# Four graph layers on one core: source look-ups split over two phases, one addition moved to TensorE, scaled unit matrices formed on ScalarE

## The chip, the core and the metric

The kernel runs on one core of a Trainium2 chip. Its engines are TensorE (PE in the profile; PEld is its weight load), VectorE (DVE), ScalarE (ACT), GpSimd (POOL) and the queue of SyncE (SP), which issues the plain transfers. GpSimd issues all indirect transfers here: gathers and scatters of one row for each of 128 partitions. The metric is device time in microseconds, lower is better.

## The reference, cut to what matters

50,000 nodes with 256 features, 25,000 edges sorted by target. Four layers, each added to its input and normalised:

```python
x = _layernorm(x + _L0_gnn_ref(x, edge_index, W, b))                    # GraphSAGE: mean of neighbours, relu, unit length
x = _layernorm(x + _L1_gnn_ref(x, edge_attr_64, W, A, src, dst))        # attention over edges
x = _layernorm(x + _L2_gnn_ref(x, edge_index, edge_weight, ...))        # two graph convolutions, then x @ Wp.T + bp
x = _layernorm(x + _L3_gnn_ref(x, edge_index, W1, ..., W2, ...))        # two GAT layers with 4 heads, elu after each
# a graph convolution, self loops included:
msg = h[row] * norm[:, None]            # norm = dis[row] * ew * dis[col]; for the self loop it is dis[col] ** 2
out = segment_sum(msg, col) + b
# elu: max(x, 0) + min(exp(x), 1) - 1
```

## The kernel before, in words

The kernel renumbers the nodes. Those that are the target of an edge or fill a hole come first ("lo", 198 tiles of 128 rows), the others ("hi", 198 tiles) have no incoming edge and need no neighbour. All work runs over 99 pairs of tiles. The program is a row of phases. Each phase has its own instruction streams and semaphores, and it ends with a barrier of all engines. Inside a phase `in_turn` writes each engine's order out: a stage with an even lag, or with lag and kind of its own, comes in every second round; within a round a plain stage function issues its instructions when its turn in the list comes, and a function with `yield` issues them piece by piece afterwards. An engine is in order, so what stands behind a waiting instruction waits too. The loop body covers 18 rounds, which is 9 pairs.

The phases that the change touches, with their place in the trace:

- **Node order** (`node_order`, up to 1423 us). GpSimd first looks up the nodes that fill holes: one indirect transfer for each of 198 tiles, 99 of them (`LEAD`) before anything else. Then it gathers the rows of the hi nodes for `HiSage` (two transfers a pair), with one further hole look-up behind each pair. Then it scatters the table `t_code` (198 transfers), looks up `lastpos` (2), and looks up the position of every edge's source, `srcpos` (198). Beside this VectorE and TensorE sort (until 352 us), then all engines but GpSimd run `HiSage`, and after it `HiConvolutions`, both over the hi nodes. The next phase begins when both sides are through.
- **GraphSAGE over the lo nodes** (`sage_phase`, 1423 to 2038 us). GpSimd issues four gathers a pair: two of source rows (`rows`) and two of own rows (`xlo`), into rings of 9 pairs. It does not need `srcpos`; the edge scores of the next phase are the first to need it.
- **First convolution over the lo nodes** (`first_gcn_phase`, about 2920 to 3475 us). For a pair, VectorE forms `own`, the unit matrix scaled by `dis2` of the tile (the self loop), and `hot`, the matrix that adds the edges' rows. TensorE's `sums` multiplies the gathered rows by `hot` and the own rows by `own` into `pa`; ScalarE copies `pa` to `aT` (`copies_a`); VectorE mends the tile borders (`carries`); TensorE multiplies by the weights (`products_a`); VectorE adds the bias (`biases`); ScalarE `relus`; VectorE `ys` and statistics; ScalarE `stds` and `outs`.
- **First GAT layer** (`first_gat_phase`, 4620 to 5272 us), with the last layer of the hi nodes beside it (`HiLastGat`). For the hi nodes ScalarE forms `exhi` (exp) and `abovehi` (relu), and VectorE joins them with the residual `x3hi` in two instructions of 512 columns. The last GAT layer, over the lo nodes, already adds the residual and the relu part on TensorE, by products with the unit matrix (`bases`).

Of the kernel before, what the change touches and what calls it, by code (L numbers as in the profile page):

```python
# [46 lines left out]
NCHUNK = ETILES // CHUNK  # L47

# [573 lines left out]

def node_order(nc, a, g):

    LEAD = 99
    PARTS, PERBANK = 3, 50
    with Phase(nc) as ph:
# [30 lines left out]
        with nc.Block() as block:  # L658
# [11 lines left out]
            @block.gpsimd  # L670
            def _(pool):
                pool.iota(iotaq[:], [[1, NQ]], base=0, channel_multiplier=0, allow_small_or_imprecise_dtypes=True).then_inc(bases, 1)
                pool.iota(natural[:], [[P, NQ]], base=0, channel_multiplier=1, allow_small_or_imprecise_dtypes=True).then_inc(bases, 1)
                pool.iota(lopos[:], [[1, ETILES]], base=0, channel_multiplier=NQ).then_inc(bases, 1)
                pool.wait_ge(ranked, 1)
                pool.wait_ge(written, 16)

                def hole(t):
                    pool.indirect_dma_start(g["nodelo"][:, t:t + 1], None, g["holes"],  # L679
                                            bass.IndirectOffsetOnAxis(rankx[:, t:t + 1], 0), bounds_check=LO - 1,  # L680
                                            oob_is_err=False).then_inc(held, 16)
                for t in range(LEAD):
                    hole(t)
                pool.wait_ge(asked, 3)
                for m in range(PAIRS):
                    sage.gather(pool, m)
                    hole(LEAD + m)
                pool.wait_ge(held, ETILES * 16)
                pool.wait_ge(traced, 16)
                pool.wait_ge(bases, 3)  # L690
                for t in range(ETILES):
                    pool.indirect_dma_start(g["code"], bass.IndirectOffsetOnAxis(g["nodelo"][:, t:t + 1], 0), lopos[:, t:t + 1], None,  # L692
                                            bounds_check=N - 1, oob_is_err=False).then_inc(scattered, 16)
                pool.wait_ge(scattered, ETILES * 16)
                for h in range(2):
                    pool.indirect_dma_start(g["lastpos"][:, h:h + 1], None, g["code"],
                                            bass.IndirectOffsetOnAxis(g["lastnode"][:, h:h + 1], 0), bounds_check=N - 1,
                                            oob_is_err=False).then_inc(srced, 16)
                for t in range(ETILES):
                    pool.indirect_dma_start(g["srcpos"][:, t:t + 1], None, g["code"],  # L700
                                            bass.IndirectOffsetOnAxis(g["src"][:, t:t + 1], 0), bounds_check=N - 1,
                                            oob_is_err=False).then_inc(srced, 16)
                pool.wait_ge(srced, (ETILES + 2) * 16)
# [908 lines left out]
class HiLastGat:  # L1612


    def __init__(self, ph, g):
# [9 lines left out]
        self.exped, self.lifted, self.added, self.made = (ph.sem(n + "_hi") for n in ("exped", "lifted", "added", "made"))  # L1625
# [11 lines left out]
    def on_sync(self, sp):  # L1637
        def loads(t):
            need(sp, self.exped, t, back=self.R)
            load(sp, self.ps, self.p, self.loaded, t, ETILES)  # L1640
            need(sp, self.added, t, back=self.R)
            load(sp, self.x3s, self.x3, self.in_x3, t, ETILES)
        return [(0, 1, loads)]

    def on_scalar(self, act):
# [14 lines left out]
        return [(12, 1, outs), (5, 1, stds), (2, 1, elus)]  # L1660

    def on_vector(self, dve, steps):
        R, stat = self.R, self.stat

        def ys(t):
            s, r = t.slot(R), t.slot(self.RG)
            need(dve, self.exped, t)
            dve.scalar_tensor_tensor(self.ex[s][:], self.ex[s][:], 1.0, self.above[s][:], ALU.min, ALU.add).then_inc(self.lifted, 1)
            yield
            need(dve, self.lifted, t)  # L1670
            landed(dve, self.in_x3, t, 16)
            need(dve, self.made, t, back=self.RG)
            dve.scalar_tensor_tensor(self.y[r][:], self.ex[s][:], -1.0, self.x3[s][:], ALU.add, ALU.add).then_inc(self.added, 1)
# [7 lines left out]
        return [(7, 1, weights), (3, 1, ys)]  # L1681
# [21 lines left out]
def sage_phase(nc, a, g):  # L1703
# [4 lines left out]
    with Phase(nc) as ph:  # L1708
# [16 lines left out]
                                "normed", "added", "made", "marked"))  # L1725
        x1s, marks = tiled(g["x1"], NQ), tiled(g["marks"], NQ)
        with nc.Block() as block:
            @block.gpsimd
            def _(pool):
                pool.wait_ge(zeroed, 1)  # L1730
                for m in range(PAIRS):
# [6 lines left out]
                    gathers(pool, xlo[s], x, g["nodelo"], m, got_x[s])  # L1738

# [590 lines left out]
def first_gcn_phase(nc, g):  # L2330

    RG, R = 9, 3
    with Phase(nc) as ph:
# [11 lines left out]
            ph.sem(n + "_lo") for n in ("hotted", "summed", "turned_a", "carry_done", "product", "biased", "rectified", "added", "made"))  # L2345
        xzs, z7s, y6s = (tiled(g[k], NQ) for k in ("xz", "z7", "y6"))
        with nc.Block() as block:
# [23 lines left out]
            def _(pe):  # L2371
                def sums(t):
# [3 lines left out]
                    need(pe, hotted, t)  # L2376
                    need(pe, turned_a, t, back=1)
# [15 lines left out]
            def _(act):  # L2393
# [5 lines left out]

                def relus(t):  # L2400
# [15 lines left out]
                in_turn(act, [(2, 0, copies_a), (6, 0, relus), (8, 0, stds), (10, 0, outs)])  # L2416

            @block.vector
            def _(dve):
# [6 lines left out]
                def hots(t):  # L2426
                    s = t.slot(R)
                    need(dve, summed, t, back=R)
                    for j in range(GT):
                        dve.tensor_scalar(own[s][:, j, :], g["ident"][:], g["dis2"][:, t.tile(j)], None, ALU.mult)  # L2430
# [270 lines left out]
def first_gat_phase(nc, g):  # L2701
# [3 lines left out]
    with Phase(nc) as ph:  # L2705
# [30 lines left out]
        with nc.Block() as block:  # L2736
# [29 lines left out]
            def _(pe):  # L2766
# [24 lines left out]
                in_turn(pe, [(6, 0, transposes), (8, 0, products), (1, 0, sums)])  # L2791
# [251 lines left out]
```

## Time and profile before

| | |
|---|---|
| three timed runs | 6177.63, 6188.65, 6192.43 us; median 6188.65 us |
| the profiled execution | 6192.48 us, its span 6190.8 us |
| busy, share of the span | PE 4553.6 us (74%), DVE 4729.3 (76%), ACT 3154.2 (51%), POOL 3394.6 (55%) |
| granted clock of TensorE, mean | 0.884 of full speed |

Busy shares of the whole span say little here, since the phases have different bounds and a barrier stands between them. A transfer "on POOL" is the time in which GpSimd writes its descriptors; about 0.3 us lie between two of them. PE's matmuls in 32 bits show as two instructions each.

### The profile page before, as it was taken

How to read it: one execution, taken by the hardware profiler on the slowest of the kernel's cores; microseconds unless marked ns; L12 is line 12 of the kernel's file. 1: busy time of each engine (PE TensorE's matmuls, PEld its weight loads, DVE VectorE, ACT ScalarE, POOL GpSimd, SP SyncE). 2: the span in 40 equal slices, each digit the busy share in tenths (PEclk: the TensorE clock that was granted, in tenths of full speed). 3: DMA queues.
4: the chain of work that ended last, by engine and by line, in shares of the span. 5: the costliest groups of instructions: out<-in, count | busy, mean ns of one | idle time of the engine just before them, and what ended most of it. 6: DMA issues, size and time to landing. Idle time of an engine off the chain costs nothing. (4 is left out here: it accounts for less than half of the span.)

```text
span 6190.8 us, 108855 instructions
## 1 busy us (share of the span) xinstructions
PE 4553.6 (74%) x23950; PEld 3633.1 (59%) x23950; DVE 4729.3 (76%) x16303; ACT 3154.2 (51%) x6743; POOL 3394.6 (55%) x3190
## 2 busy tenths in 40 slices
PE   1528769977999699697777799996958888005776
PEld 1214447865777588576666688885745555004665
DVE  6927767866888688797988788887569998208887
ACT  0008866754666355255444455553738888003555
POOL 0277777776775660264433322223747775764776
PEclk6869989988999899799999899998979999557887
DMA  3005679633443677376666566665848887204665
GB/s 67 1 11 193 197 148 161 177 125 103 142 142 116 202 245 241 124 250 207 197 186 192 186 211 208 207 204 156 224 132 251 252 252 218 59 3 130 190 192 160
DMA packets 695304, 1030.99 MB, mean 167 GB/s; under 512 B 233289, under 2 KB 293147, under 8 KB 694974
## 3 DMA queue, kind: packets, MB, share of 16 engines
q1 hardware_dynamic: 561662, 766.68, 40.4%
q0 software_dynamic: 133312, 261.08, 15.8%
q14 instruction: 266, 2.18, 0.1%
q8 instruction: 64, 1.05, 0.1%
HBM read 608.15 MB, written 420.58 MB: 166 GB/s over the span
## 5 line engine op out<-in xcount | busy, mean ns | idle before, releaser
L989 POOL DMA_INDIRECT rows<-t_p,srcpos x396 | 436.2, 1102 | 256.4 <-POOLq L140 136.2
L989 POOL DMA_INDIRECT rows<-t_z,srcpos x198 | 200.9, 1015 | 542.9 <-PE pa L2542 437.0
L1957 POOL DMA_INDIRECT got<-t_scores,srcpos x396 | 420.7, 1062 | 127.5 <-issue 127.5
L989 POOL DMA_INDIRECT rows<-t_x,srcpos x198 | 197.8, 999 | 376.3 <-POOLq L140 276.3
L989 POOL DMA_INDIRECT rows<-t_xz,srcpos x198 | 199.8, 1009 | 337.5 <-PE pa L2382 257.9
L679 POOL DMA_INDIRECT nodelo<-t_holes,rankx x198 | 249.9, 1262 | 189.8 <-DMA t_holes<-holesT 129.8
L1032 DVE SCALAR_TENSOR_TENSOR aT<-aT,wside 128x2 f32<-128x2 f32 x1584 | 275.5, 216 | 45.4 <-ACT aT L1792 9.7
L1631 POOL DMA_INDIRECT out_dram<-ohi,order x198 | 217.3, 1098 | 144.0 <-ACT ohi L1608 92.9
L974 PE MATMUL bank<-ident,xs 128*128 128x128 f32 x792 | 127.1, 284 | 214.3 <-DMA xs<-in_x_dram,order 176.5
L982 PE MATMUL po<-w6T,aT 128*128 128x256 f32 x792 | 206.8, 406 | 77.2 <-DVE aT L1032 77.1
L2902 POOL DMA_INDIRECT out_dram<-o,nodelo x198 | 214.8, 1085 | 82.5 <-issue 52.0
L989 POOL DMA_INDIRECT rows<-in_x_dram,src x198 | 213.5, 1078 | 78.9 <-issue 58.5
L2789 PE MATMUL po<-g2w,vT 128*128 128x264 f32 x792 | 256.4, 451 | 0.0
L2943 PE MATMUL base<-x,ident 128*128 128x256 f32 x396 | 157.2, 485 | 130.5 <-ACT above L2955 127.4
L700 POOL DMA_INDIRECT srcpos<-t_code,src x198 | 217.6, 1099 | 63.2 <-issue 63.2
L692 POOL DMA_INDIRECT t_code<-lopos,nodelo x198 | 209.2, 1057 | 71.5 <-issue 68.8
L974 PEld LDWEIGHTS bank<-ident,xs 128*128 128x128 f32 x792 | 92.6, 143 | 264.4 <-DMA xs<-in_x_dram,order 204.4
L989 POOL DMA_INDIRECT xlo<-in_x_dram,nodelo x198 | 204.2, 1031 | 73.8 <-issue 61.1
L1122 ACT ACTIVATE xTs<-bank 128x512 f32<-128x512 f32 x99 | 56.9, 575 | 362.5 <-PE bank L974 362.5
L1957 POOL DMA_INDIRECT got<-t_marks,srcpos x198 | 201.9, 1020 | 64.2 <-issue 64.2
L989 POOL DMA_INDIRECT xs<-in_x_dram,order x198 | 198.8, 1004 | 60.4 <-issue 57.3
L1780 PE MATMUL po<-w,xT 128*128 128x256 f32 x792 | 229.0, 412 | 0.0
(592 smaller groups left out, 16518.0 us busy)
## 6 DMA issues: line engine op xcount, KB each, us to landing
t_x<-x SPq DMA_DIRECT2D x198, 256.0 KB
t_p<-p SPq DMA_DIRECT2D x198, 256.0 KB
phi<-t_p SPq DMA_DIRECT2D x198, 256.0 KB, 3.3
plo<-t_p SPq DMA_DIRECT2D x198, 256.0 KB
t_x<-x1s SPq DMA_DIRECT2D x99, 256.0 KB
t_xz<-x1s SPq DMA_DIRECT2D x99, 256.0 KB
xs<-t_x SPq DMA_DIRECT2D x99, 256.0 KB
t_z<-zhi SPq DMA_DIRECT2D x99, 256.0 KB
```

The costliest lines, as they stand in the source:

```text
L679: pool.indirect_dma_start(g["nodelo"][:, t:t + 1], None, g["holes"], bass.IndirectOffsetOnAxis(rankx[:, t:t + 1], 0), bounds_check=LO - 1, ...
L692: pool.indirect_dma_start(g["code"], bass.IndirectOffsetOnAxis(g["nodelo"][:, t:t + 1], 0), lopos[:, t:t + 1], None, bounds_check=N - 1, o ...
L700: pool.indirect_dma_start(g["srcpos"][:, t:t + 1], None, g["code"], bass.IndirectOffsetOnAxis(g["src"][:, t:t + 1], 0), bounds_check=N - 1 ...
L974: last = pe.transpose(bank[:, c, j, :], x[:, j, c * P:(c + 1) * P], ident[:])
L982: ins = pe.matmul(bank[:, j, 0:hi - lo], xT[:, c, j, :], w[:, c, lo:hi], start=first and c == 0, stop=(c == 1))
L989: pool.indirect_dma_start(out[:, j, :], None, table, bass.IndirectOffsetOnAxis(idx[:, m * GT + j:m * GT + j + 1], 0), bounds_check=table.s ...
L1032: last = dve.scalar_tensor_tensor(aT[:, :, j, c:c + 1], p[:, :, c:c + 1], w[:, turn.tile(j), side], aT[:, :, j, c:c + 1], ALU.mult, ALU.add)
L1631: pool.indirect_dma_start(self.g["out"], bass.IndirectOffsetOnAxis(self.g["order"][:, ETILES + m * GT + j:ETILES + m * GT + j + 1], 0), se ...
L1780: last = pe.matmul(po[:, j, :], part[s][:, c, j, :], g["w0"][:, 2 * k + c, :], start=False, stop=(k == 1 and c == 1))
L1957: pool.indirect_dma_start(got[:, t, :], None, src, bass.IndirectOffsetOnAxis(g["srcpos"][:, t:t + 1], 0), bounds_check=P * NQ - 1, oob_is_ ...
L2789: last = pe.matmul(po[:, j, 0:CW], vT[t.slot(R)][:, c, j, :], g["g2w"][:, c, :], start=False, stop=(c == 1))
L2902: pool.indirect_dma_start(g["out"], bass.IndirectOffsetOnAxis(g["nodelo"][:, m * GT + j:m * GT + j + 1], 0), o[m % RG][:, j, :], None, bou ...
```

## The change

It has three parts.

1. **Look-ups.** `LEAD` goes from 99 to 16, so 83 hole look-ups move from ahead of `HiSage`'s gathers to behind them. Of the 198 source look-ups, 60 (`EARLY`) stay in node order and 138 move into `sage_phase`, one or two behind the four gathers of each pair.
2. **Last layer of the hi nodes**, in the first GAT layer. VectorE's two additions become one, which reads PSUM. TensorE adds `x3hi` and `abovehi` there by four products with the unit matrix (three new banks of PSUM, `basehi`). Stages after it stand one round later.
3. **First convolution.** ScalarE forms the two matrices `own` of a pair, as the last stage of its round; TensorE's `sums` waits for it (`owned`). VectorE forms only `hot`.

```diff
-    LEAD = 99
+    LEAD = 16
@@ node_order, GpSimd
                 for m in range(PAIRS):
                     sage.gather(pool, m)
                     hole(LEAD + m)
+                for t in range(LEAD + PAIRS, ETILES):
+                    hole(t)
...
-                for t in range(ETILES):
-                    pool.indirect_dma_start(g["srcpos"][:, t:t + 1], None, g["code"],
-                                            bass.IndirectOffsetOnAxis(g["src"][:, t:t + 1], 0), bounds_check=N - 1,
-                                            oob_is_err=False).then_inc(srced, 16)
-                pool.wait_ge(srced, (ETILES + 2) * 16)
+                for t in range(EARLY):
+                    source_place(pool, g, t, srced)
+                pool.wait_ge(srced, (EARLY + 2) * 16)
@@ sage_phase, GpSimd
                     gathers(pool, xlo[s], x, g["nodelo"], m, got_x[s])
+                    for t in range(EARLY + m * (ETILES - EARLY) // PAIRS, EARLY + (m + 1) * (ETILES - EARLY) // PAIRS):
+                        source_place(pool, g, t, srced)
+                pool.wait_ge(srced, (ETILES - EARLY) * 16)
@@ HiLastGat
+    def on_tensor(self, pe):
+        ident = self.g["ident"]
+
+        def bases(t):
+            s = t.slot(self.R)
+            need(pe, self.exped, t)
+            landed(pe, self.in_x3, t, 16)
+            need(pe, self.added, t, back=self.R)
+            for j in range(GT):
+                pe.matmul(self.base[s][:, j, :], ident[:], self.x3[s][:, j, :], start=True, stop=False)
+                last = pe.matmul(self.base[s][:, j, :], ident[:], self.above[s][:, j, :], start=False, stop=True)
+            last.then_inc(self.laid, 1)
+        return [(3, 1, bases)]
@@ HiLastGat, VectorE
-            need(dve, self.exped, t)
-            dve.scalar_tensor_tensor(self.ex[s][:], self.ex[s][:], 1.0, self.above[s][:], ALU.min, ALU.add).then_inc(self.lifted, 1)
-            yield
-            need(dve, self.lifted, t)
-            landed(dve, self.in_x3, t, 16)
+            need(dve, self.laid, t)
             need(dve, self.made, t, back=self.RG)
-            dve.scalar_tensor_tensor(self.y[r][:], self.ex[s][:], -1.0, self.x3[s][:], ALU.add, ALU.add).then_inc(self.added, 1)
+            dve.scalar_tensor_tensor(self.y[r][:], self.ex[s][:], 1.0, self.base[s][:], ALU.min, ALU.add).then_inc(self.added, 1)
@@ first_gcn_phase
+                    need(pe, owned, t)
...
+                def owns(t):
+                    s = t.slot(R)
+                    need(act, summed, t, back=R)
+                    for j in range(GT):
+                        last = act.activation(own[s][:, j, :], g["ident"][:], ACT.Copy, scale=g["dis2"][:, t.tile(j)])
+                    last.then_inc(owned, 1)
...
-                in_turn(act, [(2, 0, copies_a), (6, 0, relus), (8, 0, stds), (10, 0, outs)])
+                in_turn(act, [(2, 0, copies_a), (6, 0, relus), (8, 0, stds), (10, 0, outs), (0, 0, owns)])
...
-                        dve.tensor_scalar(own[s][:, j, :], g["ident"][:], g["dis2"][:, t.tile(j)], None, ALU.mult)
```

The order on GpSimd from the end of node order into GraphSAGE, before (`t_code` is the table of positions, `rows` and `xlo` the gathers of GraphSAGE):

```order
L679 DMA nodelo<-t_holes,rankx 128x1
L692 DMA t_code<-lopos,nodelo 50688x1 x198
L696 DMA lastpos<-t_code,lastnode 99x1 x2
L700 DMA srcpos<-t_code,src 128x1 x198
L658 UNCONDITIONAL_BRANCH
L139 ISA
L1728 UNCONDITIONAL_BRANCH
L989 DMA rows_4<-in_x_dram,src 128x256 x2
L989 DMA xlo_4<-in_x_dram,nodelo 128x256 x2
```

The same place on GpSimd after the change:

```order
L687 DMA nodelo<-t_holes,rankx 128x1 x84
L702 DMA t_code<-lopos,nodelo 50688x1 x198
L706 DMA lastpos<-t_code,lastnode 99x1 x2
L627 DMA srcpos<-t_code,src 128x1 x60
L666 UNCONDITIONAL_BRANCH
L141 ISA
L1748 UNCONDITIONAL_BRANCH
L997 DMA rows_4<-in_x_dram,src 128x256 x2
L997 DMA xlo_4<-in_x_dram,nodelo 128x256 x2
L627 DMA srcpos<-t_code,src 128x1
```

In `nodelo` 84 look-ups stand ahead of the scatter where one stood, 60 source look-ups remain of 198, and each pair of GraphSAGE has one or two behind its four gathers.

The order on ScalarE in the loop of the first convolution, after the change (before, the same five rows without `own`):

```order
L2429 ACTIVATE own_8<-ident,dis 128x128 x2
L2423 ACTIVATE aT_8<-pa 128x512
L2436 ACTIVATE r_8<-t_8 128x512
L2441 ACTIVATE std_lo_8<-mv_lo_8,eps 128x2
L1030 ACTIVATE z_8<-y_8,coef_lo_8 128x256 x2
```

`own` for pair t stands behind `z` of pair t-5 and ahead of `aT` of pair t, which is the copy of the sum that needs this `own`.

The order on TensorE in the loop of the first GAT layer, one pair, after the change (`basehi` is new, the other rows are those of before):

```order
L1663 MATMUL basehi_11<-x3hi_11,ident 128x256
L1664 MATMUL basehi_11<-abovehi_11,ident 128x256
L1663 MATMUL basehi_11<-x3hi_11,ident 128x256
L1664 MATMUL basehi_11<-abovehi_11,ident 128x256
L2804 MATMUL pg<-rows_11,hot_11 128x256
L2805 MATMUL pg<-aself,hot_11 128x4
L2804 MATMUL pg<-rows_11,hot_11 128x256
L2805 MATMUL pg<-aself,hot_11 128x4
L982 MATMUL pv<-ident,v_11 128x128 x4
L2818 MATMUL po<-b,ones 128x264
L2820 MATMUL po<-g2w,vT_11 128x264 x2
```

The four products stand between the last product with `g2w` and the sums of the next pair.

## Rows read from the trace of the kernel before

**Rows 1.** Busy time in four stretches: node order twice, GraphSAGE, first GAT

```profile
885.00:1117.00 232.00, 210.63 (x1119) 179.28 (x1117) 181.49 (x556) 159.93 (x323) 173.52 (x164) 0.99 0.95 151
1140.00:1320.00 180.00, 180.00 (x998) 158.81 (x998) 163.78 (x499) 144.31 (x291) 139.67 (x123) 1.00 0.53 183
1500.00:1840.00 340.00, 329.20 (x1742) 262.15 (x1741) 292.66 (x1446) 234.21 (x637) 264.06 (x250) 0.99 0.49 143
4680.00:5240.00 560.00, 451.18 (x1964) 311.79 (x1964) 536.23 (x1403) 466.66 (x805) 387.29 (x344) 0.93 0.82 249
```

**Rows 2.** GpSimd's transfers by tile, node order: ns min/median/max, first and last start

```profile
L679 POOL DMA_INDIRECT nodelo<-t_holes,rankx x22: 999/3062/4084, 268.0 to 339.7; - x22
...
L989 POOL DMA_INDIRECT xs<-in_x_dram,order x198: 994/998/1262, 441.8 to 834.9; - x198
...
L692 POOL DMA_INDIRECT t_code<-lopos,nodelo x198: 981/982/1442, 839.8 to 1116.9; - x198
...
L700 POOL DMA_INDIRECT srcpos<-t_code,src x198: 992/997/1449, 1131.4 to 1410.9; - x198
```

**Rows 3.** Timeline where node order ends: start, us, engine, line, operation

```profile
1351.78 0.69 DVE L1355 TENSOR_TENSOR t<-t,yhi 128x512 f32<-128x512 f32 x1 [0.69 <-ACT t L1309]
...
1422.75 0.07 DVE L1827 MEMSET sc<- 128x16 f32 x1 [70.27 <-PEq L140]
...
1430.73 1.00 POOL L989 DMA_INDIRECT rows<-in_x_dram,src  x1 [18.87 <-DVE rows L1831]
```

**Rows 4.** Timeline where GraphSAGE ends

```profile
2021.47 0.26 PE L1777 MATMUL po<-b,ones 3*128 3x256 bf16 x1 [0.78 <-ACT relu L1803]
...
2038.33 1.05 POOL L1954 DMA_INDIRECT lasts<-t_marks,lastpos  x1 [56.11 <-POOLq L140]
```

**Rows 5.** Timeline of one pair in the first convolution

```profile
3186.59 0.60 ACT L2398 ACTIVATE aT<-pa 128x512 f32<-128x512 f32 x1 [1.77 <-PE pa L2382]
...
3187.45 1.99 PE L982 MATMUL po<-w6T,aT 128*128 128x256 f32 x8 [0.90 <-DVE aT L1032]
...
3188.38 0.29 DVE L2430 TENSOR_SCALAR own<-ident,dis 128x128 f32<-128x128 f32 x1
...
3188.49 0.29 ACT L2409 ACTIVATE std_lo<-mv_lo,eps 128x2 f32<-128x2 f32 x1 [0.79 <-DVE mv_lo L1007]
...
3188.69 1.08 ACT L1022 ACTIVATE z<-y,coef_lo 128x256 f32<-128x256 f32 x2
...
3189.43 0.49 PE L2381 MATMUL pa<-hot,rows 128*128 128x128 f32 x2
...
3189.48 0.69 DVE L2451 TENSOR_TENSOR t<-po,add 128x512 f32<-128x512 f32 x1
...
3191.52 0.60 ACT L2398 ACTIVATE aT<-pa 128x512 f32<-128x512 f32 x1 [1.75 <-PE pa L2382]
...
3192.01 0.62 ACT L2404 ACTIVATE r<-t 128x512 f32<-128x512 f32 x1
```

**Rows 6.** Timeline of ScalarE in the second convolution

```profile
3702.62 0.90 ACT L2583 ACTIVATE own<-zin,dis 128x256 f32<-128x256 f32 x2
```

**Rows 7.** Timeline of the first GAT layer

```profile
4906.18 0.65 DVE L1668 SCALAR_TENSOR_TENSOR exhi<-exhi,abovehi 128x512 f32<-128x512 f32 x1
...
4917.24 0.63 PE L974 MATMUL pv<-ident,v 128*128 128x128 f32 x4
...
4917.80 0.28 PE L2787 MATMUL po<-b,ones 3*128 3x264 bf16 x1
...
4919.10 0.28 PE L2787 MATMUL po<-b,ones 3*128 3x264 bf16 x1
```

**Rows 8.** Timeline of TensorE in the last GAT layer

```profile
5922.48 0.69 PE L2943 MATMUL base<-x,ident 128*128 128x256 f32 x2 [1.49 <-ACT above L2955]
...
5924.33 0.67 PE L2932 MATMUL pg<-rows,hot 128*128 128x256 f32 x2
...
5925.49 0.28 PE L2933 MATMUL pg<-aself,hot 128*128 x2
```

More of the change, by code:

```diff
@@ L47 @@
 NCHUNK = ETILES // CHUNK
+EARLY = 60
 def build(nc, a, out):
@@ L620, in _, with source_place @@
                 link(last_)
+def source_place(pool, g, t, sem):
+    pool.indirect_dma_start(g["srcpos"][:, t:t + 1], None, g["code"], bass.IndirectOffsetOnAxis(g["src"][:, t:t + 1], 0),
+                            bounds_check=N - 1, oob_is_err=False).then_inc(sem, 16)
 def node_order(nc, a, g):
-    LEAD = 99
+    LEAD = 16
     PARTS, PERBANK = 3, 50
@@ L1624, in __init__ @@
         self.scattered = ph.ring("scattered", RG)
-        self.exped, self.lifted, self.added, self.made = (ph.sem(n + "_hi") for n in ("exped", "lifted", "added", "made"))
+        self.exped, self.laid, self.added, self.made = (ph.sem(n + "_hi") for n in ("exped", "laid", "added", "made"))
+        self.base = [ph.ps(f"basehi{s}", row) for s in range(R)]
         self.ps, self.x3s = tiled(g["p2"], NQ), tiled(g["x3"], NQ)
@@ L1640, in loads @@
             load(sp, self.ps, self.p, self.loaded, t, ETILES)
-            need(sp, self.added, t, back=self.R)
+            need(sp, self.laid, t, back=self.R)
             load(sp, self.x3s, self.x3, self.in_x3, t, ETILES)
         return [(0, 1, loads)]
+    def on_tensor(self, pe):
[10 more added lines that the diff above has]
+        return [(3, 1, bases)]
     def on_scalar(self, act):
@@ L1659, in outs @@
             self.stat.scaled(act, self.o[t.slot(self.RG)], self.y[t.slot(self.RG)], t).then_inc(self.made, 1)
-        return [(12, 1, outs), (5, 1, stds), (2, 1, elus)]
+        return [(13, 1, outs), (6, 1, stds), (2, 1, elus)]
     def on_vector(self, dve, steps):
@@ L1680, in weights @@
             yield from stat.weights(dve, steps, t)
-        return [(7, 1, weights), (3, 1, ys)]
+        return [(8, 1, weights), (4, 1, ys)]
 class Alone:
@@ L1725, in sage_phase @@
                                 "normed", "added", "made", "marked"))
+        srced = ph.sem("srced")
         x1s, marks = tiled(g["x1"], NQ), tiled(g["marks"], NQ)
@@ L2345, in first_gcn_phase @@
             ph.sem(n + "_lo") for n in ("hotted", "summed", "turned_a", "carry_done", "product", "biased", "rectified", "added", "made"))
+        owned = ph.sem("owned")
         xzs, z7s, y6s = (tiled(g[k], NQ) for k in ("xz", "z7", "y6"))
@@ L2790, in products @@
                     last.then_inc(product, 1)
-                in_turn(pe, [(6, 0, transposes), (8, 0, products), (1, 0, sums)])
+                in_turn(pe, [(6, 0, transposes), (8, 0, products), (1, 0, sums)] + hi.on_tensor(pe))
             @block.scalar
```

## The prediction

> **What bounds the kernel now.** The page's busy shares come first: no engine is above 76% of the span, because phases with different bounds follow one another. So each of the three parts is read in its own stretch. The windows [rows 1] print, after the stretch's bounds and length, the busy time of PE, PEld, DVE, ACT and POOL with their instructions, then granted clock, DMA share and GB/s. The reader is to see four things. In node order (first two rows) the 24 TensorE matmuls of a pair give the pace of the hi layers: 1119/24 = 46.6 pairs in 232 us, 4.98 us a pair, while the scatter of `t_code` runs, and 998/24 = 41.6 in 180, 4.33 us a pair, later. In GraphSAGE TensorE is busy 329 of 340 us, so it is the bound, and GpSimd has 25% idle. In the first GAT layer VectorE is busy 536 of 560 us, TensorE 451 at a clock of 0.93: VectorE is the bound.
>
> Next the tiles of GpSimd [rows 2]: its transfers follow one another without a break from the first hole look-up to `srcpos`, and the `xs` gathers go on to 834.9, so the first hi layer is paced by GpSimd. Then the end of node order [rows 3]: the last VectorE instruction of the hi side ends at 1352.5, the last `srcpos` at about 1412, and the next phase opens at 1422.75. So GpSimd ends this phase, by 60 us. [Rows 4] give the end of GraphSAGE.
>
> Last, one pair of the first convolution [rows 5]. A pair takes 3191.52 - 3186.59 = 4.93 us (ScalarE's `aT` twice). VectorE's `t` starts at 3189.48, as TensorE's product ends (3187.45 + 1.99 = 3189.44), and this product started once VectorE had mended `aT` (its releaser). Carries, products, `t`, carries is a loop with no `own` in it: while the product lasts, VectorE has time for `own` and `hot`.
>
> **Part 1, the look-ups.** Before, 99 hole look-ups precede the gathers. Beside VectorE's sort a slot takes (339.7 - 268.0)/21 = 3.41 us, afterwards, hole and gathers mixed, (834.9 - 441.8)/296 = 1.328 us [rows 2]. With 16 ahead, the first `xs` gather is at 268.0 + 16 x 3.41 = 323, five more slots are slow, and the last gather of 297 slots ends at 339.7 + (313 - 22) x 1.328 = 726, 110 us sooner than at 836. The 83 holes left over take 83 x 1.33 = 110, so the scatter starts at about 840 as before. The convolutions of the hi nodes begin about 110 earlier, near 775 for 885, but the scatter now lies beside more of their pairs. Before: 52.4 pairs remain at 1117, x 4.33 = 227, end 1344. After: 15.0 pairs in the 65 us up to 840, 277/4.98 = 55.6 beside the scatter, the last 28.4 x 4.33 = 123, end 1240. That is 104 us less, so the last VectorE instruction ends at 1248.5. GpSimd ends its 60 `srcpos` at 1131.4 + 60 x 1.41 = 1216 ((1410.9 - 1131.4)/197 gives 1.42), no longer last. Closing a phase cost at most 1422.75 - 1411.9 = 10.9 us; I take 6. Eight us then lie between the first memset and the first gather [rows 3]: first gather of GraphSAGE at 1262.5 for 1430.73, 168 us less.
>
> In GraphSAGE each pair now has 4 + 138/99 = 5.39 transfers. The window gives 340/250 = 1.36 us for one, which is an upper end, since GpSimd waited for TensorE there; (0.998 + 0.30) = 1.30 us is the lower end. I take 1.348, between node order's 1.328 and 1.36: 534 x 1.348 = 720 us (694 to 726). TensorE needed 2021.47 - 1430.73 = 591 us for the 99 pairs, 5.97 each, against 7.27 now: GpSimd becomes the bound of this phase. Behind it the tail of 2038.33 - 2021.47 = 16.9 stays, +1 for the last look-ups: the next phase opens at 1262.5 + 720 + 18 = 2000 for 2038.3. **Part 1: -38 us**, from -64 (1.30 each) to -15 (1.36 each is -32, and 17 more if a fifth of the gain at the front fails to come).
>
> Why not more: of 168 us gained at the front, 130 are given back, since 138 transfers moved from a place where only GpSimd worked to one where they outweigh TensorE.
>
> **Part 2, `own` on ScalarE.** VectorE loses two instructions of 0.20 to 0.29 us, but these lay in the shadow of the product. Nothing is gained as long as the product sets `t`. What is new is a chain: `sums` waits for `own`, which stands last on ScalarE behind `z`, and `aT` of the same pair waits for `sums`. From rows 5 the loop is: start of `sums` to `aT` 3191.52 - 3189.43 = 2.09; `aT` 0.49; `r` 0.51 (issue to issue); `std` 0.20; two `z` 1.00; two `own`; 0.06 to the next `sums`. Together 4.35 plus two `own`. The trace has no 128x128 form on ScalarE here: two of 128x256 take 0.90 [rows 6], the upper end; twice VectorE's 0.28 = 0.56 is the lower. I take 0.70, nearer the lower by size. 5.05 against 4.93 to 4.95: +0.10 x 99 = **+10 us** (0 at 0.56 and a little slack, +30 at 0.90). A gain isn't excluded: if `t` waited for VectorE's own queue in many pairs, 0.2 to 0.58 x 99 = 20 to 58 would come back.
>
> The Trainium skill ("ScalarE: Activation LUTs", section "What ACT_TABLE_LOAD costs") gives an ACTIVATE 186 ns + 0.833 per column, 93 ns more for a pointer operand, and 93 ns of overlap between two: by it, two of 128 columns are about 0.68 us, and the loop 5.03, an estimate. For 256 columns it gives 0.49, and rows 6 agree with 0.90 for two.
>
> **Part 3, last layer of the hi nodes.** VectorE loses one of two 0.65 us instructions [rows 7]: from 560/89.3 = 6.27 us a pair (1964/22 matmul records = 89.3 pairs in the window) to about 5.65. TensorE's pair, at full clock: transposes 0.56 (4917.24 to 4917.80), products 2 x 1.30 (4917.80 to 4919.10), the new bases 5924.33 - 5922.48 = 1.85 [rows 8], sums 5925.49 - 5924.33 + 0.14 = 1.30. Sum 6.31. ScalarE has 466.66/89.3 = 5.2 and GpSimd 387.29/89.3 = 4.3 of busy time, with gaps below 5.7. So TensorE becomes the bound, +0.04 x 99 = **+4 us**. The other bounds are below nothing too: -20 if the bases take two thirds of rows 8, where they may have waited for ScalarE, +50 at the old clock.
>
> **Sum**, against the profiled execution's 6192.5: -38 + 10 + 4 = -24, 6168.5. The profiled execution is 3.8 above the median of the runs, so about **6164 us**. 0.3% is 18.6 us, which is about what a measurement of this kernel can tell from no change: faster is under 6170, slower over 6207.
>
> **The rivals.**
> (a) *Slower: the bases at a clock that stays low.* The granted clock is 0.93 in the first GAT window, with TensorE busy 81%. If it stays there with TensorE as the bound, a pair is 6.31/0.93 = 6.79 us: +52 for +4, and 6213. It decides from about 6.75 us a pair. For it: that clock was granted with 81% busy. Against: where TensorE was 97% busy (GraphSAGE) or 100% (hi convolutions) the clock was 0.99 and 1.00 [rows 1]. 0.16.
> (b) *Part 3 gives VectorE's instruction back.* If the bases overlap and TensorE needs under 5.7, -0.6 x 99 = -59 for +4: 6102. Against: the sum of TensorE's rows. 0.13.
> (c) *The convolution gets faster*, by 20 to 58 us instead of +10, if VectorE's queue was the bound: about 6115. For: VectorE has no idle mark in rows 5. Against: `t` starts 0.04 after the product. 0.06.
> (d) *Look-ups cheaper*, at 1.30 in GraphSAGE: part 1 is -64, time 6138. 0.12.
> (e) *Look-ups are slow beside VectorE.* The holes took 3.06 us (median) beside the sort [rows 2]. If the moved ones meet that in GraphSAGE, 138 x 2.0 = +280, 6440; it decides from 1.42 us a transfer. Against: in GraphSAGE four gathers a pair already ran beside VectorE, 264.06/250 = 1.06 us each. The Trainium skill ("SBUF — State Buffer", section "Who interferes with whom") says that VectorE in its 2-port modes and GpSimd lock each other out of a shared port; the slow hole look-ups agree, no run here shows which of the modes was at work. 0.03.
> (f) *The change does nothing:* the front gain fully returned. It lies at the forecast's upper end and has no chance of its own.
>
> **How the numbers follow.** The forecast has 0.50, its own range 6140 to 6190 (part 1 from -64 to -15, the others a few us around their value). With (b) and (c) 0.19 lies near or below 6115, with (a) and (e) 0.19 above 6207. The range cuts off half of (b), part of (a) and all of (e): 6112 to 6206. Faster than 6170: 0.27 of the forecast's 0.50 and (b), (c), (d): 0.58. Same: the other 0.23 of the forecast and 0.04 of (a). Slower: the rest of (a), and (e): 0.15.
>
> **What would show it.** First `xs` gather near 323, scatter still at about 840, first gather of GraphSAGE near 1262, there 7.3 us a pair with GpSimd never idle and TensorE waiting for gathers; next phase at 2000. In the first convolution 5.05 us a pair and TensorE's `sums` released by `own`; under 4.93 speaks for (c). In the first GAT layer 6.3 us a pair, TensorE near 100% at clock 1.0 and VectorE waiting for `laid`; a clock of 0.93 and 6.8 speak for (a), 5.7 for (b). The prediction is wrong above all if two phases lose at once, or if the 60 us in which GpSimd alone worked at the end of node order don't vanish.

## The result, and the profile after

Four timed runs of the changed kernel gave 6093.74 to 6111.61 us, median 6104.26; the kernel before had 6187.85 beside them. The ratio is 0.9861, 95% interval 0.9849 to 0.9873: **84 us faster**. The forecast was 6164, its range ended at 6112. The sign was right, the size was not.

The profiled execution (span 6102.3 us for 6190.8) tells where the time came from. The first transfer of each phase marks its start. These are the tile groups of GpSimd's gathers (duration min/median/max, then first and last start), before:

```profile
L989 POOL DMA_INDIRECT rows<-t_x,srcpos x198: 992/998/1082, 2583.2 to 2879.9; - x198
...
L989 POOL DMA_INDIRECT rows<-t_xz,srcpos x198: 992/998/1697, 2924.1 to 3417.2; - x198
...
L989 POOL DMA_INDIRECT rows<-t_z,srcpos x198: 992/998/1833, 3488.3 to 4160.9; - x198
```

and after:

```profile
L997 POOL DMA_INDIRECT xs<-in_x_dram,order x198: 994/998/3062, 321.8 to 724.3; - x198
...
L997 POOL DMA_INDIRECT rows<-in_x_dram,src x198: 994/998/1267, 1245.4 to 1952.7; - x198
...
L997 POOL DMA_INDIRECT rows<-t_x,srcpos x198: 992/998/1106, 2526.2 to 2824.1; - x198
...
L997 POOL DMA_INDIRECT rows<-t_xz,srcpos x198: 992/998/1275, 2868.3 to 3357.6; - x198
...
L997 POOL DMA_INDIRECT rows<-t_z,srcpos x198: 992/998/1832, 3422.6 to 4094.9; - x198
...
L997 POOL DMA_INDIRECT rows<-t_p,srcpos x396: 992/1035/1559, 4556.3 to 6059.8; - x198
```

With rows 2 to 4 and the first look-up of scores before the last GAT layer (5280.76 before, 5190.29 after):

| start of | before | after | difference | change in the stretch ahead of it |
|---|---|---|---|---|
| GraphSAGE | 1430.7 | 1245.4 | -185.3 | -185.3 |
| edge scores behind it | 2038.3 | 1981.4 | -56.9 | +128.4 |
| first convolution | 2924.1 | 2868.3 | -55.8 | +1.1 |
| second convolution | 3488.3 | 3422.6 | -65.7 | **-9.9** |
| first GAT layer | 4621.4 | 4556.3 | -65.1 | +0.6 |
| scores of the last GAT layer | 5280.8 | 5190.3 | -90.5 | **-25.4** |
| end of the span | 6190.8 | 6102.3 | -88.5 | +2.0 |

So, by these two executions, part 1 brought 57 us (forecast 38), part 2 brought 10 (forecast: cost 10), part 3 brought 25 (forecast: cost 4). The three terms were 19, 20 and 29 us too pessimistic. The 10 us of part 2 are the least certain: the stretch of the first convolution took 559.0 to 568.1 us in the six kernels of this record that leave it as it was, 554.3 to 559.2 in the three that have part 2 and nothing else altered in it, so by the means (562.5 and 556.7) it is 6.

**Part 1.** The windows of after that answer to [rows 1] (same columns):

```profile
840.00:1117.00 277.00, 263.79 (x1435) 228.31 (x1433) 235.23 (x716) 207.35 (x418) 208.33 (x189) 1.00 0.97 170
...
1300.00:1900.00 600.00, 500.18 (x2495) 380.02 (x2494) 422.25 (x2067) 339.55 (x917) 463.16 (x450) 0.98 0.37 111
...
4615.00:5130.00 515.00, 515.00 (x2568) 407.21 (x2567) 469.47 (x1252) 449.75 (x770) 373.98 (x336) 1.00 0.87 261
```

In GraphSAGE 450 transfers in 600 us are 1.333 each: GpSimd has no gap left, as forecast, and TensorE is down from 97% to 83%. Beside the scatter the hi layers ran 1435/24 = 59.8 pairs in 277 us, 4.63 each. The end of node order, as in [rows 3], and of GraphSAGE, as in [rows 4]:

```profile
1218.77 0.69 DVE L1363 TENSOR_TENSOR t<-t,yhi 128x512 f32<-128x512 f32 x1 [0.69 <-ACT t L1317]
...
1228.41 1.00 POOL L627 DMA_INDIRECT srcpos<-t_code,src  x1 [0.30 <-issue]
...
1237.41 0.07 DVE L1850 MEMSET sc<- 128x16 f32 x1 [17.95 <-PEq L142]
...
1245.38 1.00 POOL L997 DMA_INDIRECT rows<-in_x_dram,src  x1 [15.97 <-DVE rows L1854]
```

```profile
1958.06 1.00 POOL L627 DMA_INDIRECT srcpos<-t_code,src  x1 [0.30 <-issue]
...
1981.42 1.06 POOL L1977 DMA_INDIRECT lasts<-t_marks,lastpos  x1 [22.36 <-issue]
```

The last VectorE instruction of the hi side ends at 1219.5, and GpSimd's last look-up, at 1229.4, closes the phase, by 10 us. The forecast had the hi side at 1248.5 and GpSimd at 1216. GpSimd was late because the scatter of `t_code` ran from 843.1 to 1129.9, for 839.8 to 1116.9 before [rows 2].

**Part 3.** TensorE in the first GAT layer, one pair, answering to [rows 7, 8]:

```profile
4905.63 0.59 PE L2804 MATMUL pg<-rows,hot 128*128 128x256 f32 x2
...
4906.86 0.63 PE L982 MATMUL pv<-ident,v 128*128 128x128 f32 x4
...
4907.42 0.28 PE L2818 MATMUL po<-b,ones 3*128 3x264 bf16 x1
...
4909.93 0.59 PE L1663 MATMUL basehi<-x3hi,ident 128*128 128x256 f32 x2
...
4911.66 0.59 PE L2804 MATMUL pg<-rows,hot 128*128 128x256 f32 x2
```

A pair takes 4911.66 - 4905.63 = 6.03 us. TensorE is busy 515 of 515 us at a granted clock of 1.00 (last window above): it is the bound, as forecast, but with 6.03 instead of 6.31. By its parts: sums 1.23 (forecast 1.30), transposes 0.56 (0.56), products 2.51 (2.60), bases 1.73 (1.85).

The clock does not make this difference. The rows that the forecast took its prices from had the full clock too (granted clock behind the five busy times):

```profile
4917.20:4920.50 3.30, 3.30 (x18) 2.35 (x17) 3.27 (x9) 3.28 (x6) 2.03 (x2) 1.00 0.65 195
5922.40:5925.80 3.40, 3.30 (x16) 2.72 (x16) 3.25 (x10) 2.16 (x4) 2.79 (x3) 1.00 0.75 255
```

It lies in where each row begins and ends. These two rows of the kernel before stand beside those of [rows 7, 8]:

```profile
4920.31 0.59 PE L2773 MATMUL pg<-rows,hot 128*128 128x256 f32 x2
...
5923.01 0.59 PE L2944 MATMUL base<-above,ident 128*128 128x256 f32 x2
```

The first product with `g2w` takes 1.30 us to the start of the next, but the second only 4920.31 - 4919.10 = 1.21 to the start of the sums, so two are 2.51 and not 2 x 1.30. The bases of rows 8 begin behind a wait of 1.49 us: the first two instructions take 0.53 us to the next start, the others 0.44 on average, and 0.43 after the change, where TensorE never waits. The sums of rows 8 are those of the last GAT layer: 0.67 us, 0.51 to the next start; the first layer's own, in an unbroken row (4920.31, and after the change), take 0.59, 0.43 to the next.

### The profile page after: what moved, and what is told of

It reads as the page before. It is cut to its first block and busy times, and to the rows that moved or that the text cites. A ratio compares the mean times of both kernels' runs of the same rounds, so it can differ in the third digit from the quotient of the medians.

```text
span 6102.3 us, 110423 instructions
## 1 busy us (share of the span) xinstructions
PE 4652.6 (76%) x24742; PEld 3751.8 (61%) x24742; DVE 4639.9 (76%) x16006; ACT 3207.4 (53%) x6941; POOL 3387.8 (56%) x3190
## 3 DMA queue, kind: packets, MB, share of 16 engines
q8 instruction: 66, 1.08, 0.1%
## 5 line engine op out<-in xcount | busy, mean ns | idle before, releaser
L2406 PE MATMUL pa<-hot,rows 128*128 128x128 f32 x792 | 167.6, 295 | 157.7 <-ACT own L2429 89.1
L2406 PEld LDWEIGHTS pa<-hot,rows 128*128 128x128 f32 x792 | 126.3, 201 | 194.0 <-issue 141.3
L627 POOL DMA_INDIRECT srcpos<-t_code,src x198 | 205.2, 1036 | 60.3 <-issue 58.5
L2820 PE MATMUL po<-g2w,vT 128*128 128x264 f32 x792 | 229.2, 412 | 0.0
L2627 ACT ACTIVATE xT<-px 128x512 f32<-128x512 f32 x99 | 59.1, 597 | 319.1 <-PE px L982 319.1
L1119 PE MATMUL bank<-w,xTs 128*128 128x256 f32 x792 | 226.6, 409 | 0.0
```

The costliest lines, as they stand in the source:

```text
L1119: last = pe.matmul(self.po[s][:, j, :], self.xT[s][:, c, j, :], g["w0"][:, c, :], start=False, stop=(c == 1))
L2406: pe.matmul(o, rows[r][:, j, cs], hot[s][:, j, :], start=True, stop=False)
L2820: last = pe.matmul(po[:, j, 0:CW], vT[t.slot(R)][:, c, j, :], g["g2w"][:, c, :], start=False, stop=(c == 1))
```

## Experiments

### Each part alone

`p1_lookups` has part 1 alone, `p2_own` part 2, `p3_bases` part 3, each as in the diff above and on the kernel before.

> Part 1 alone, on the kernel before. By the trace of the whole change GraphSAGE's end came 57 us sooner (2038.3 to 1981.4), so 57 us are expected, 6131 in the timed runs, with the first gather of GraphSAGE at 1245 and the next phase at 1981. If part 1 only brings the 38 us of the prediction and the rest of the change's 84 us came from elsewhere, 6150.

Measured 6136.12 us, 55 us faster than the 6191.23 beside it, ratio 0.9915 (0.9896 to 0.9934). GraphSAGE started at 1246.9, the scores at 1982.4: the 57 us are part 1's own.

> Part 2 alone. By the trace of the whole change the first convolution is 10 us shorter (6178): a steady pair grows from 4.95 to 5.02 us, and what makes up for it are the pairs at the turn of VectorE's loop body, every ninth, which cost 16 us for two of them before and 14 after. Rival, the prediction's: 10 us longer (6198), since the steady pairs alone decide. Second rival: the gain needs the other parts, then no difference.

Measured 6187.05, ratio 0.9989 (0.9980 to 0.9998): 4 us less by the medians, 1 to 12 by the interval. The phase took 3486.7 - 2927.5 = 559.2 us for 564.2, which by itself shows nothing (see the spread above). The sign of the first theory, half its size; the prediction's +10 is refuted.

> Part 3 alone. TensorE as the bound at full clock: 6.03 us a pair for 6.21, the first GAT phase 25 us shorter, 6163. The clock granted there 1.00 for 0.93. Rival (a) of the prediction: the clock stays at 0.93, then 6.5 us a pair and 6215.

Measured 6228.61, ratio 1.0052 (1.0036 to 1.0069): **38 us slower** by the medians, and all of it in the first GAT layer (5322.2 - 4623.3 = 698.9 us for 659.4). Both expectations missed. Seven pairs of nine took 6.03 us, as in the whole change. But at each of the eight turns of the loop body one pair took 10 to 12 us and the next 8 to 11. The timeline there:

```profile
4790.66 0.69 DVE L2836 TENSOR_TENSOR rows<-rows,alpha 128x512 f32<-128x512 f32 x1 [4.03 <-issue]
...
4793.04 0.48 DVE L2845 SCALAR_TENSOR_TENSOR ag<-ag,wlane,pg 128x256 f32<-128x256 f32 x1 [1.29 <-issue]
...
4794.26 1.19 PE L2784 MATMUL pg<-rows,hot 128*128 128x256 f32 x2 [3.98 <-DVE ag L2850]
```

with the window behind it:

```profile
4794.00:4798.00 4.00, 3.74 (x13) 3.02 (x13) 3.84 (x12) 1.30 (x3) 1.02 (x1) 0.50 0.29 73
```

VectorE idles 4.03 us with nothing in the profile to wait for, at the first instruction of its loop body, then 1.29 us more a few instructions on. TensorE idles 3.98 us for it, and then runs in 1.19 us what takes 0.59 elsewhere, at a granted clock of 0.50. The profile's row of the queue that carries instructions (packets, MB, share) points to what VectorE waited for. In the kernel before:

```profile
q14 instruction: 266, 2.18, 0.1%
```

and in `p3_bases`:

```profile
q14 instruction: 306, 2.51, 0.1%
```

40 packets more, five for each of eight stalls, of 8.2 KB each (2.51 MB in 306). Packets of this queue start at 4788.48, 4791.18 and 4793.75, within and around the two idle times shown. So the reading is that VectorE's code was fetched again at each turn of the loop; the next run tests it.

### Is it the place of the loop in VectorE's stream?

Part 2 removes 72 instructions of VectorE's compiled stream ahead of the GAT loop (each place where `own` was formed, in the loop and in the turns written out around it), part 3 alone removes none ahead of its phase but 25 in the turns written out ahead of the loop. So the same loop body lies elsewhere in the two kernels. `p3_pad` only moves it:

```diff
 first_gat_phase, VectorE, ahead of the loop
                 dve.wait_ge(zeroed, 1)
+                for _ in range(56):
+                    dve.wait_ge(zeroed, 1)
```

(two such waits become one instruction: 28 instructions).

> Part 3 alone, with 28 empty instructions (waits that are already met) put on VectorE ahead of the loop of the first GAT layer. Alone, part 3 made the kernel 38 us slower, by stalls of 4 to 5 us at the turn of VectorE's loop body, every ninth pair, with the bound of the other pairs at 6.03 us. Theory: whether the turn stalls depends on where the loop lies in VectorE's instruction stream, and the shift brings it back to about the place that it had before part 3. Then the stalls go, the phase takes 634 us for 699, and the kernel 6165. Rival: the stalls come from part 3 itself (TensorE as the bound, its clock), then 6228 as without the shift.

Measured 6166.79, ratio 0.9957 (0.9941 to 0.9974), phase 632.8 us (5256.3 - 4623.5). The stalls are gone, and so are the packets:

```profile
q14 instruction: 266, 2.18, 0.1%
```

28 empty instructions are worth 62 us (6228.6 to 6166.8). The rival (TensorE's clock, or the bound itself) is refuted. Part 3 is worth -25 or +38 us, by the place where its loop happens to lie. In the whole change it was part 2 that moved it, by the count of instructions; parts 2 and 3 without part 1 were not run.

### The turn of the loop in the first convolution

The same stall is in this phase in both kernels, in eight turns. Before (timeline):

```profile
3170.83 0.29 DVE L2430 TENSOR_SCALAR own<-ident,dis 128x128 f32<-128x128 f32 x1 [3.95 <-issue]
...
3173.21 0.63 PE L2381 MATMUL pa<-hot,rows 128*128 128x128 f32 x2
...
3175.85 3.70 PE L982 MATMUL po<-w6T,aT 128*128 128x256 f32 x8 [0.72 <-DVE aT L1032]
```

and the window behind the stall (same columns as rows 1):

```profile
3173.00:3179.50 6.50, 5.78 (x20) 4.81 (x20) 3.77 (x17) 2.40 (x5) 2.00 (x2) 0.51 0.15 35
```

After:

```profile
3113.94 0.60 DVE L2462 TENSOR_SCALAR hot<-iota,slot,normk 128x128 f32<-128x128 f32 x2 [3.63 <-issue]
...
3115.53 0.64 PE L2406 MATMUL pa<-hot,rows 128*128 128x128 f32 x2
...
3118.09 1.93 PE L990 MATMUL po<-w6T,aT 128*128 128x256 f32 x8
```

In the kernel before the stall of 3.95 us is followed by a granted clock of 0.51, and the eight products with the weights fall into it: 3.70 us for 1.99 [rows 5]. After the change the sums (0.64 for 0.39) take the low clock and the products run at 1.93. By the starts of ScalarE's `aT`, the two pairs at this turn took 10.0 + 6.1 us before, and 8.6 + 5.0 after. Over all eight turns the two pairs took 124.5 us before and 110.1 after (1.8 less a turn), the other 82 pairs 407.6 and 414.9 (4.97 and 5.06 each): -14.4 + 7.3 = -7 us, and the rest of the 9.9 lies at the phase's two ends. Both signs hold beyond this pair of executions: the sixteen pairs at the turns took 121.7 to 128.8 us in the six kernels with the old convolution and 110.1 to 113.0 in the three with part 2, the other 82 took 405.1 to 408.1 and 414.9 to 415.4. Why a turn got cheaper is read from the one turn above, not tested. `b_warm` keeps TensorE busy during the stall, in the kernel before:

```diff
 first_gcn_phase, TensorE, sums
+                    if t.off == 0 and not isinstance(t.i, int):
+                        for k in range(14):
+                            pe.matmul(warm[:], g["ident"][:], g["ident"][:], start=True, stop=True)
```

> The kernel before with 14 more products of 128x128 on TensorE (into a bank that nobody reads, 3.1 us) ahead of the first sums of each loop body in the first convolution, where TensorE otherwise idles 3.9 us for VectorE's stall. If the low clock behind that idle time (0.51) is what makes the turn cost 3.70 us for the next products instead of 1.99, the two pairs at a turn take 14.1 us for 16.2, and the phase is 15 to 20 us shorter, 6170. Rival: the clock doesn't matter there, no difference or a few us more.

Measured 6191.11, ratio 0.9998 (0.9988 to 1.0007); the phase took 556.6 us for 564.2. TensorE behind a stall:

```profile
3170.06 3.29 PE L2377 MATMUL warm<-ident 128*128 128x128 f32 x28
...
3175.07 0.39 PE L2385 MATMUL pa<-hot,rows 128*128 128x128 f32 x2
...
3178.49 2.00 PE L982 MATMUL po<-w6T,aT 128*128 128x256 f32 x8 [1.91 <-DVE aT L1032]
```

The products stayed at their fast durations (0.39 and 2.00 us), so the reading of the clock is right, but it was not worth 15 to 20 us: TensorE then waits 1.91 us for VectorE, which is still behind. The sixteen pairs at the turns took 119.0 us, for 124.5 before and 121.7 to 128.8 in all six kernels with this convolution, so 3 to 10 us were gained, by one execution, and the time of the runs shows no difference.

### Where the stall goes and comes

`a_pad` is the whole change with 308 such waits (154 instructions) ahead of the loop of the first convolution.

> The whole change with 154 empty instructions on VectorE ahead of the loop of the first convolution, which moves the three later loops too. If the place in the instruction stream decides over the stalls at the turn of the loop body, they go from the first convolution (about 3.6 us and its aftermath in each of 8 turns, 30 us in all) and from the second, and don't come to the first GAT layer; the empty instructions cost up to 6 us at the phase's start. 6104 becomes 6060 to 6085. Rival: the stall belongs to any loop body of this length, then 6104 to 6110.

Measured 6149.73, ratio 0.9939 (0.9921 to 0.9956): 45 us slower than the whole change. The stalls stayed, with a second one now:

```profile
3131.54 0.60 DVE L2464 TENSOR_SCALAR hot<-iota,slot,normk 128x128 f32<-128x128 f32 x2 [3.33 <-issue]
...
3135.89 0.36 DVE L1040 SCALAR_TENSOR_TENSOR aT<-aT,wside 128x2 f32<-128x2 f32 x2 [1.23 <-issue]
```

The phase took 567.6 us for 554.3, since the empty instructions delay its first pair by 11 us, and the stretch from the second convolution to the first GAT layer, whose loop has moved too, 1159.0 for 1133.7. The second convolution had the larger loss. Its body (398 instructions) stalls at each of its eight turns in every kernel; nine of its pairs took 68.8 us in the whole change, after an idle time of 2.91 us, and 70.9 to 72.8 in `a_pad`, with more and a second one:

```profile
3709.04 0.17 DVE L2728 COPY sc<-po 128x16 f32<-128x16 f32 x1 [3.78 <-issue]
...
3711.32 0.88 DVE L2703 SCALAR_TENSOR_TENSOR z<-x2in,inv,bpw 128x256 f32<-128x256 f32 x2 [1.00 <-issue]
```

With this miss the loops could be set side by side (instructions counted in VectorE's compiled stream, without labels; start modulo 256):

| loop | body | start | stalls |
|---|---|---|---|
| first GAT, before | 294 | 207 | no |
| first GAT, `p3_bases` | 279 | 182 | yes |
| first GAT, `p3_pad` | 279 | 210 | no |
| first GAT, after | 279 | 110 | no |
| first GAT, `a_pad` | 279 | 8 | no |
| first convolution, before | 357 | 49 | yes |
| first convolution, after | 321 | 13 | yes |
| first convolution, `a_pad` | 321 | 167 | yes |

One rule fits all eight: edges every 128 instructions, at about 64 and 192, and a stall where the body lies over three of them. It also fits every other loop of VectorE in all these kernels, counted in the instruction records of their traces: GraphSAGE's body (384) and the second convolution's (398) can't lie over fewer than three, and VectorE stood still for 2.7 us or more at each of their turns; at 181 the second lies over four edges, and that is where `a_pad` lost. The bodies of 52 to 266 instructions never lay over three, and none of them stood still for more than 1.2 us at every turn; nor did the first GAT layer's (279 or 294) in the kernels not listed, where it lay over two. The Trainium skill ("Runtime: NRT & Kernel Launch", section "Instruction fetch mechanics") says that an engine other than TensorE holds two blocks of 256 instructions, and that a taken branch to a place outside of them stalls for a fetch. The stalls agree with its mechanism, but not with its size of a block: for fixed edges every 256, the bodies at 13 and at 167 would need theirs at two different places (13 to 78, and 167 to 232), and the packets counted above are of 8.2 KB. The measurement decides here. `a_fit` is a test on a place not yet seen: 80, 12 and 16 empty instructions ahead of the attention loop, the first convolution's and the first GAT's put the convolution's body at 105.

> The whole change with empty instructions on VectorE at three places (80 ahead of the attention loop, 12 ahead of the first convolution's, 16 ahead of the first GAT layer's). Form of the theory that fits all loops so far: the turn stalls when the loop body touches four blocks of 128 instructions of VectorE's stream. Counted in the compiled stream, the body of the first convolution (321 instructions) starts 0.05 into a 256 in the whole change and 0.65 in the kernel with 154 empty ones, both over three block edges; at 0.41 it lies over two. So the stalls of about 3.6 us in each of 8 turns should go from the first convolution and from it alone: phase 520 to 530 us for 554, kernel 6075 (6065 to 6085). Rival: a body over 300 instructions always stalls, then 6104 to 6112.

Measured 6086.48, ratio 0.9836 (0.9818 to 0.9854), just above its range. The first convolution took 526.4 us (3408.2 - 2881.8), within its own, no stall at a turn is left in it, nearly all of its pairs run at 5.02 to 5.18, and 39 packets are gone against the whole change's 265:

```profile
q14 instruction: 226, 1.85, 0.1%
```

The rival falls. The total is 18 us below the whole change; the phase brought 28, and node order happened to end 12 us later in the profiled execution (GraphSAGE at 1257.0).

### ScalarE's chain

One pair of the first convolution in the whole change, answering to [rows 5]:

```profile
3133.27 1.89 PE L990 MATMUL po<-w6T,aT 128*128 128x256 f32 x8
...
3133.47 0.60 ACT L2423 ACTIVATE aT<-pa 128x512 f32<-128x512 f32 x1 [2.16 <-PE pa L2407]
...
3133.97 0.62 ACT L2436 ACTIVATE r<-t 128x512 f32<-128x512 f32 x1
...
3134.49 0.28 ACT L2441 ACTIVATE std_lo<-mv_lo,eps 128x2 f32<-128x2 f32 x1
...
3134.67 1.08 ACT L1030 ACTIVATE z<-y,coef_lo 128x256 f32<-128x256 f32 x2
...
3135.66 0.68 ACT L2429 ACTIVATE own<-ident,dis 128x128 f32<-128x128 f32 x2
...
3136.43 0.46 PE L2406 MATMUL pa<-hot,rows 128*128 128x128 f32 x2 [1.27 <-issue]
...
3138.49 0.60 ACT L2423 ACTIVATE aT<-pa 128x512 f32<-128x512 f32 x1 [2.16 <-PE pa L2407]
```

3138.49 - 3133.47 = 5.02 us, forecast 5.05. The chain is as drawn: `aT`, `r`, `std`, `z`, `own`, `sums`, `aT`; two `own` cost 0.68 us. `a_own_first` takes `z` out of it:

```diff
-                in_turn(act, [(2, 0, copies_a), (6, 0, relus), (8, 0, stds), (10, 0, outs), (0, 0, owns)])
+                in_turn(act, [(2, 0, copies_a), (6, 0, relus), (8, 0, stds), (0, 0, owns), (10, 0, outs)])
```

> The whole change with ScalarE's own placed ahead of the two z instead of behind them. If the chain from sums over aT, r, std, z, own back to sums sets the steady pair (5.02 us), taking the 1.0 us of z out of it gives the pair back to the loop of carries, products and t, 4.93 to 4.95 us or a little under: 7 us off in 88 steady pairs, 6097. Rival: VectorE is the bound of the steady pair, then nothing changes, 6104.

Measured 6100.84, ratio 0.9860 (0.9841 to 0.9880); the difference to the whole change is within the noise of the runs, but the phase shows it: 547.9 us for 554.3, the 82 pairs away from the turns 406.4 for 414.9, undisturbed ones at 4.95.

> The same with ScalarE's own placed ahead of the two z as well. If the stalls are gone, all pairs of the first convolution run at the loop of carries, products and t, about 4.95 us: 5 to 10 us below the one without this, 6068. If they aren't, 6098.

`best`, both together, measured 6071.57, ratio 0.9810 (0.9793 to 0.9826): it beats both kernels, by 120 and 33 us. The first convolution takes 515.5 us for 564.2 in the kernel before. The eight stalls of the second convolution (2.7 to 3.0 us each) are still in it; a shorter body there was not tried.

### Part 1, half by half

> Of part 1 only the first half: 16 hole look-ups ahead instead of 99, all 198 source look-ups still in node order. The hi convolutions end 130 us sooner, but GpSimd, which has as many transfers in node order as before, still ends the phase at about 1412: no difference, 6190. The prediction's own reading (the phase's end follows GpSimd) says the same; a rival in which the hi side sets the end would give 130 us less.

One execution: 6181.67 us, GraphSAGE at 1427.1 for 1430.7. `LEAD` alone does nothing that can be told from noise: GpSimd still ends node order.

> Of part 1 only the second half: 138 source look-ups moved into GraphSAGE, but 99 hole look-ups still ahead of the gathers. The hi convolutions then end node order at 1352, the first gather of GraphSAGE is at 1368 instead of 1431, but the phase behind it takes 735 us instead of 608: next phase at 2103 for 2038, 65 us slower, 6255. Rival (moving look-ups away from the phase that GpSimd ends is worth what it shortens): 50 us faster.

One execution: 6246.46 us, 54 us slower than the runs beside it. GpSimd's gathers there:

```profile
L997 POOL DMA_INDIRECT rows<-in_x_dram,src x198: 994/1002/1277, 1361.9 to 2070.3; - x198
```

GraphSAGE starts at 1361.9 and its successor at 2099.0, 61 us later than before. So neither half gains, and together they bring 57 us: the second half needs the hi side out of the way at the end of node order, which the first half does.

> The whole change with 150 of the 198 source look-ups left in node order instead of 60. Both phases are bound by GpSimd in the whole change, so where a look-up stands makes no difference as long as GpSimd stays the bound of both: 90 look-ups more in node order make it 118 us longer (GraphSAGE's first gather at 1364 for 1245), 90 fewer in GraphSAGE make that phase 118 us shorter, down to TensorE's 591. 6104, within 8. Rival: the gain grows with the number of look-ups moved, then only a third of the 57 us is left, 6140.

`EARLY = 150` in the whole change: 6105.69, ratio 0.9861 (0.9845 to 0.9878). GraphSAGE starts at 1359.6, 114 us later than with 60, and its scores at 1986.4, 5 us later. What counts is that GpSimd never idles over the two phases; whether 60 or 150 of the look-ups stay in the first doesn't. With all 198 there (`p1_lead_only`) nothing is gained.

## Why the prediction was wrong

- **Node order, the start of the hi side** (forecast 110 us earlier, and 168 us at GraphSAGE). Gathers: right, 321.8 to 724.3 for 323 to 726. But the convolutions' first product came 880.1 - 753.6 = 127 us sooner, not 110, and the first GraphSAGE gather 185. TensorE's first instruction of them, before and after:

```profile
880.09 1.11 PE L974 MATMUL bank<-ident,xs 128*128 128x128 f32 x4 [34.09 <-DMA xs<-t_x]
```

```profile
753.57 1.12 PE L982 MATMUL bank<-ident,xs 128*128 128x128 f32 x4 [18.32 <-DMA xs<-t_x]
```

  Before, this first load lay beside the scatter; after, the change-over lies ahead of the scatter. The wait before was 15.8 us longer: 6.1 us were idle times of VectorE by "issue" in the last pairs of the first hi layer (1.11, 1.08 and 3.91), 6.3 lie between its last store and the load (865.32 to 874.30 before, 748.09 to 750.79 after), 3.0 between the load and the product. That the scatter slowed the transfers is argued from the timeline, not tested. With 4.63 us a pair beside the scatter instead of 4.98, the hi side ended 29 us before its forecast (1219.5 for 1248.5), and of that 17 reached GraphSAGE, since GpSimd then closed the phase. The steps that failed are "near 775 for 885" and "277/4.98".
- **GraphSAGE, 720 us and the tail**: right, GpSimd the bound at 1.333 us a transfer. The sum of 736 us (1981.4 - 1245.4) for 738 is partly luck: the transfers took 714 for 720 and the tail 22 for 18.
- **Part 2, +10 us.** The step "+0.10 x 99" failed. 0.10 was nearly right (0.07 to 0.09 measured), but the 99 pairs were not all alike: eight turns of the loop body, which the prediction didn't price, got 1.8 us cheaper each and more than paid for it. "Nothing is gained as long as the product sets `t`" holds for steady pairs only.
- **Part 3, +4 us.** The bound was named rightly, its size was not. The step that failed is the sum of TensorE's rows, "Sum 6.31": "at full clock" was right (granted clock 1.00 in both places), but "products 2 x 1.30" took the first product for both (2.51), the bases' 1.85 was read behind a wait (1.73 in an unbroken row), and the sums' 1.30 in another layer (1.23 in this one). 6.03 for 6.31, hence (6.03 - 6.27) x 99 = -24, measured -25.4. The lower bound of this term, -20, came close by luck: bases at two thirds of 1.85 make 5.69 a pair, which would be -57. Rival (a), the clock that stays low, fell: with TensorE as the bound it rose from 0.93 to 1.00.
- **What was not in it at all**: that part 3's gain depends on where VectorE's loop lies. Alone it is 38 us slower. The parts alone sum to 55 + 4 - 38 = 21 us, together they bring 84; the other 63 are the stalls that part 3 has alone (62 us by `p3_pad`). That the whole change was free of them is luck: with them it would have come to about 6166 us (an estimate, 6104 + 62), and the forecast of 6164 would have looked right.

## What to carry to other kernels

When a pair's time is added up from TensorE's rows, take each from start to start in a stretch where the engine doesn't wait, and each instruction group by itself: a row behind a wait, the first of two taken for both, and a row of another layer made 6.31 of 6.03 here. Look at the granted clock of just that stretch too; here it was not the cause. Look for idle time "by issue" at the first instruction of a loop body, at every turn, and count the instruction queue's packets: an edit that changes an engine's instruction count in one phase can switch such stalls on or off in a later one, so a part that loses alone may gain in company. Moving work between two phases pays only once what else ends the first phase is out of the way; test the halves before crediting either.

## What the hardware showed that was not expected

- VectorE's loop bodies of 279 to 357 instructions stood still for about 3 to 5 us at a turn, or not, by their place in the stream; 28 empty instructions took 62 us off, 92 others (80 and 12) another 28 us off a different phase. Each stall cost five instruction packets.
- Behind about 4 us of idle time on TensorE the granted clock was 0.50 (4794 to 4798, `p3_bases`) and 0.51 (3173 to 3179.5, the kernel before). Keeping TensorE busy through the stall kept its products fast, and was worth 0.3 to 1.2 us a turn (119.0 us over eight turns for 121.7 to 128.8, one execution).
- 154 empty VectorE instructions cost about 11 us at the start of a phase.
